# Four graph layers on one core: the key table and the late transfers are issued beside the counting by source, zeros are stored in long pieces, one-hots lie in pairs

## The chip, the core and the metric

One Trainium2 chip, one of its cores. The metric is the device time of one execution in microseconds (us), the median of three runs.

## What is computed

A graph of n = 12500 nodes with 64 features and e = 212500 edges, sorted by destination, goes through four layers. Each layer normalises the features, applies a ReLU, lets messages flow along the edges and adds the result to the features:

```python
edge_index = jnp.stack([src, dst])
h = relu(layernorm(x)); x = x + L0(h, adaptive_weight, edge_index)      # out-degree norm, sum by destination
h = relu(layernorm(x)); x = x + L1(h, edge_index, W1..W4, b1..b4)       # four graph convolutions
h = relu(layernorm(x)); x = x + L2(edge_index, edge_type, h, rel_embed, edge_weight)   # sum by source
h = relu(layernorm(x)); x = x + L3(h, src, dst, edge_attr, mlp weights)  # edge messages, sum by destination
```

Layer 0 weighs an edge by the inverse roots of how often its two ends occur as a source:

```python
deg = jax.ops.segment_sum(ones, row, num_segments=num_nodes)
deg_inv_sqrt = jnp.where(deg > 0, jax.lax.rsqrt(deg), jnp.zeros_like(deg))
edge_weight = deg_inv_sqrt[row] * deg_inv_sqrt[col]
```

## The kernel before, in words

The kernel is a sequence of stages, each a block of five instruction streams (TensorE, VectorE, ScalarE, GpSimd = POOL, SyncE = SP) that ends with a barrier of all five. The change touches the first four; behind them come the normalisations, six passes over the adjacency, the sum by source (`scatter_to_src`) and the messages (`sum_messages`), which stay as they are.

1. **`load_and_index` (L121 to L235).** The edges lie in tiles of 128 partitions x 1664: 208 groups (`k.groups`) of U = 8 edges a partition. SP loads sources and destinations (L157) and the weights of the layers (L159). VectorE makes from them the high and low digit of each source (node = high x 100 + low), a sort key and its digit per edge, and the last destination of each group (`k.tail`). SP stores keys and digits as two lines in HBM (L171, L172), waits until they have landed, and then issues three things on its one queue: the key table `key_rows`, 26608 overlapping rows of 128 keys, from HBM to HBM (L175); and the list `late` (L177), that is the edge weights `wgt` in 3 DMAs, padded copies of three edge lists, and zeros for the eight tables `scattered` that the sum by source will add into much later. A table takes three DMAs; the large one stores 12500 pieces of 256 bytes from a tile `zeros` of 128x64. Only when SP has issued all of it does its part of the block end.

2. **`count_src` (L238 to L298).** How often each node occurs as a source. For each of the 208 groups VectorE compares the digits of 8 edges with a row of numbers: one-hots of the high digit (125 columns) and of the low digit (100 columns), in float16, two buffers each. TensorE multiplies them, one matmul for each of the 8 edges (L283: 125 columns of weights, 100 moving), and adds all 1664 up in one bank. The one-hots of the 8 edges are interleaved: `(s n u)`, so that the columns of one edge lie 8 elements, 16 bytes, apart. The numbers are held in a tile `column`, each repeated U times (L258). ScalarE and VectorE take the inverse root.

3. **`prepare_chunks` (L301 to L419).** Finds where each span of 512 destinations begins in the key table. VectorE prepares two repeated rows of numbers (L334, and L336 from an iota of POOL), takes the tails apart (L337 to L344), and makes one-hots for 26 groups (L350, L351), laid out as in stage 2; TensorE counts them (L394). POOL then fetches rows of the key table by index (L320), having waited for `keys_spread`, and the keys are turned. A part of what the stage computes (`a_digit_i`, `a_digit_s`, `a_key_t` and others) lies in the tile `x`, whose features are loaded only later (L523).

4. **`build_adjacency` (L422 to L507).** Multiplies one-hots into a matrix of counts for each span and stores it. Here the one-hots already lie in pairs, `(s c n o)`: two edges next to each other, so that the columns of one edge are 2 elements, 4 bytes, apart (L454 to L457, L472).

Waits: `late_loaded` is waited for by SP in `place_windows`, behind stage 4, before anything reads the padded lists.

Of the kernel before, what the change touches and what calls it, by code (L numbers as in the profile page):

```python
# [26 lines left out]
ALU = mybir.AluOpType  # L27
# [3 lines left out]
P = 128  # L31
U = 8
# [11 lines left out]
ROW = 128  # L44
# [75 lines left out]

def load_and_index(nc, k, a):  # L121
# [5 lines left out]
    with nc.Block() as block:  # L127
# [26 lines left out]
        def _(sp):  # L154
# [19 lines left out]
            for j in range(2):  # L174
                sp.dma_start(k.key_rows[:, j * ROW:(j + 1) * ROW], bass.AP(k.key_line[j].tensor, k.key_line[j].offset, [[U, k.key_count], [1, ROW]])).then_inc(k.keys_spread, 16)  # L175
            for to, of in late:
                sp.dma_start(to, of).then_inc(k.late_loaded, 16)  # L177
# [60 lines left out]
def count_src(nc, k):  # L238

    digits, counted, copied, step, rooted = phase_sems(nc, k, "digits_ready", "counted", "digits_copied", "degree_step", "rooted")  # L240
    slot = lambda at: k.acc[:, at * P * U:(at + 1) * P * U].bitcast(F16).rearrange("p (s n u) -> p s n u", s=2, u=U)
    hi, lo = slot(0), slot(1)

    column = k.acc[:, 2 * P * U:2 * P * U + P * U // 2].bitcast(F16).rearrange("p (n u) -> p n u", u=U)
    hi_digit, lo_digit = (digit.bitcast(F16)[:, 0:k.groups * U] for digit in (k.src_i, k.dst_i))

    with nc.Block() as block:
# [48 lines left out]
        def _(act):  # L296
            act.wait_ge(step, 1)
            nc.scalar.activation(k.inv_s[:, :], k.inv_s[:, :], ACT.Sqrt).then_inc(rooted, 1)  # L298


def prepare_chunks(nc, k):  # L301
# [8 lines left out]
    with nc.Block() as block:  # L310
# [13 lines left out]
        def _(dve):  # L324
# [21 lines left out]
            for g in range(GU):  # L346
# [3 lines left out]
                nc.vector.tensor_tensor(hot_i[:, g % 2, :, :], k.a_col_part, k.a_digit_i[:, at].unsqueeze(1).to_broadcast([P, P, U]), ALU.is_equal)  # L350
                nc.vector.tensor_tensor(hot_s[:, g % 2, 0:S, :], k.a_col_part[:, 0:S, :], k.a_digit_s[:, at].unsqueeze(1).to_broadcast([P, S, U]),  # L351
# [38 lines left out]
        def _(pe):  # L390
            for g in range(GU):
                pe.wait_ge(digits, g + 1)
                for u in range(U):
                    ins = nc.tensor.matmul(k.ps[:, 0, 0:S], k.a_still[:, g % 2, :, u], k.a_moving[:, g % 2, 0:S, u],  # L394
# [27 lines left out]
def build_adjacency(nc, k):  # L422
# [6 lines left out]
    alike = lambda pair, n: pair.unsqueeze(1).to_broadcast([P, U // 2, n, 2])  # L429
    each = lambda edges, n: edges.rearrange("p (c o) -> p c o", o=2).unsqueeze(2).to_broadcast([P, U // 2, n, 2])  # L430
# [1685 lines left out]
def bass_four_graph_layers(  # L2116
# [32 lines left out]
    nb = n // m  # L2149
# [227 lines left out]
```

## Time and profile before

| what | value |
|---|---|
| median of three runs | 12875.77 us (12873.03 to 12878.04) |
| profiled execution, its own time | 12898.74 us |
| its span (first to last instruction) | 12896.7 us |
| TensorE busy | 10032.4 us, 78% |
| VectorE busy | 4216.6 us, 33% |
| POOL busy | 4501.1 us, 35% |
| mean granted clock of TensorE | 0.771 |
| HBM read and written | 1497.84 and 317.49 MB |

The busy shares are averages over stages with different limits. In the page's 40 slices (322 us each) TensorE is idle in the first and has 4 tenths in the second; the page's chain of waits follows the very end only. So the stages are read one by one, from the timeline, the windows and the groups of instructions, with times from the span's start. An SP row ("SPq") lists how long the queue was busy with issuing, not how long the data took. A busy TensorE row counts overlapping matmuls once; the length of one matmul is longer than the time from one to the next.

### The profile page before, as it was taken

Reading aid. Unit: us, or ns where it says so; the run is one execution under the profiler, and the core shown is the slowest. Engines: PE = TensorE matmul, PEld = TensorE weight load, DVE = VectorE, ACT = ScalarE, POOL = GpSimd, SP = SyncE. Lnnn points to the kernel's source line nnn. Section 1 sums busy time; section 2 is a strip of 40 time slices with the busy share of each in tenths; the row PEclk is TensorE's granted clock in tenths of the full one; section 3 lists DMA queues with packets and bytes.
Section 4 is the critical chain, followed back from the end, with each engine's and each line's share of the span. In section 5 each row is a group of like instructions: output and inputs, shape, how many; then the busy total and the mean of one; then the engine's idle time right before and its main releaser. Section 6 shows DMA issues by size and latency. Waiting matters only on the chain. (4 is left out here: it accounts for less than half of the span.)

```text
span 12896.7 us, 202664 instructions
## 1 busy us (share of the span) xinstructions
PE 10032.4 (78%) x79105; PEld 7787.2 (60%) x79105; DVE 4216.6 (33%) x5866; ACT 1664.1 (13%) x2557; POOL 4501.1 (35%) x3374
## 2 busy tenths in 40 slices
PE   0486657987998997998996888888888347777777
PEld 0484434654554564554566888888888336666666
DVE  0269982011001001001005455454555323333333
ACT  0006750001001001001001000000000011111112
POOL 0000000000000000000004888888888517777775
PEclk9996558998997998997995555555555558888889
DMA  8203445654665665664664555555555324444443
GB/s 136 52 9 144 196 182 158 197 167 148 199 182 153 197 195 163 196 184 144 199 196 106 121 121 117 121 117 120 119 119 121 89 91 119 117 119 117 119 119 89
DMA packets 1230366, 1792.56 MB, mean 139 GB/s; under 512 B 631408, under 2 KB 763882, under 8 KB 1225552
## 3 DMA queue, kind: packets, MB, share of 16 engines
q1 hardware_dynamic: 935617, 1618.86, 41.5%
q0 software_dynamic: 294320, 167.07, 9.8%
q8 instruction: 379, 6.21, 0.2%
q14 instruction: 50, 0.41, 0.0%
HBM read 1497.84 MB, written 317.49 MB: 141 GB/s over the span
## 5 line engine op out<-in xcount | busy, mean ns | idle before, releaser
L746 PE MATMUL ps<-tx 125*64 125x512 fp8e4 x36000 | 3928.7, 382 | 378.1 <-DMA tx<-pairs 297.1
L746 PEld LDWEIGHTS ps<-tx 125*64 125x64 bf16 x36000 | 2396.0, 111 | 1909.8 <-issue 429.8
L1538 POOL DMA_INDIRECT scattered<-work,tx x1664 | 2754.2, 1655 | 557.3 <-issue 500.7
L1594 PEld LDWEIGHTS ps<-rel_parts,acc 125*128 125x128 bf16 x19968 | 1669.9, 176 | 559.7 <-issue 314.8
L1594 PE MATMUL ps<-rel_parts,acc 125*128 125x64 bf16 x19968 | 1533.4, 248 | 525.3 <-DVE acc L1656 314.5
L1888 POOL DMA_INDIRECT tx<-u_table,idx_slot x1664 | 1682.7, 1011 | 682.4 <-issue 498.2
L627 POOL MEMSET acc<- 128x12800 f32 x3 | 32.3, 10764 | 5123.7 <-POOLq L1411 4874.3
L697 DVE SCALAR_TENSOR_TENSOR acc<-ps,acc 64x512 f32 x120 | 82.5, 688 | 3960.4 <-PE ps L746 3959.6
L1596 PE MATMUL ps<-tx 128*128 128x64 f32 x3328 | 1162.9, 451 | 0.0
L1942 PEld LDWEIGHTS ps<-tx 128*128 128x128 f32 x3328 | 862.5, 332 | 228.4 <-issue 195.4
L1940 PE MATMUL ps<-we,tx 128*128 128x512 f32 x832 | 551.5, 751 | 510.6 <-DVE tx L1981 510.2
L1596 PEld LDWEIGHTS ps<-tx 128*128 128x128 f32 x3328 | 945.6, 332 | 0.0
L1942 PE MATMUL ps<-tx 128*128 128x128 f32 x3328 | 817.5, 398 | 0.0
L472 PE MATMUL ps<-tx 128*128 128x201 f16 x3200 | 579.7, 354 | 267.7 <-DVE tx L457 267.7
L283 PE MATMUL ps<-acc 128*125 128x100 f16 x1664 | 381.2, 409 | 510.1 <-DVE acc L254 510.1
L1604 PE MATMUL ps<-tx 128*128 128x64 f32 x3328 | 752.4, 421 | 1.1 <-DVE tx L1684 1.1
L1604 PEld LDWEIGHTS ps<-tx 128*128 128x128 f32 x3328 | 729.8, 331 | 1.3 <-DVE tx L1684 1.3
L283 PEld LDWEIGHTS ps<-acc 128*125 128x125 f16 x1664 | 380.9, 325 | 510.1 <-DVE acc L254 510.1
L472 PEld LDWEIGHTS ps<-tx 128*128 128x128 f16 x3200 | 386.2, 132 | 460.9 <-issue 399.1
L1991 DVE TENSOR_TENSOR tx<-ps,tx 128x512 f32<-128x512 f32 x416 | 269.9, 687 | 1085.6 <-DMA tx<-u_table,idx_slot 1062.2
L1677 DVE TENSOR_SCALAR tx<-tx,part_f 128x8 int32<-128x8 f32 x208 | 53.0, 255 | 1448.2 <-POOLq L1537 1448.0
L1570 ACT COPY work<-ps 128x512 f32<-128x512 f32 x208 | 121.9, 586 | 2906.3 <-PE ps L1604 2906.3
(239 smaller groups left out, 7948.6 us busy)
## 6 DMA issues: line engine op xcount, KB each, us to landing
tx<-pairs SPq DMA_DIRECT2D x1200, 640.0 KB, 4.1
tx<-dst_pad SPq DMA_DIRECT2D x208, 512.0 KB
tx<-src_pad SPq DMA_DIRECT2D x208, 512.0 KB
more<-type_pad SPq DMA_DIRECT2D x208, 512.0 KB
tx<-in_dst SPq DMA_DIRECT2D x207, 512.0 KB
pairs<-acc SPq DMA_DIRECT2D x13, 6400.0 KB
pairs<-tx SPq DMA_DIRECT2D x12, 6400.0 KB, 16.8
tx<-pairs SPq DMA_DIRECT2D x100, 320.0 KB, 3.9
```

The costliest lines, as they stand in the source:

```text
L283: ins = nc.tensor.matmul(k.ps[0:M, 0, 0:NB], hi[:, s, 0:M, u], lo[:, s, 0:NB, u], start=first and u == 0, stop=last and u == U - 1, skip_g ...
L472: ins = nc.tensor.matmul(halves[:, 8 * (j % 2) + u, 0:2 * k.nb + 1], k.a_still_pairs[:, j % 2, u // 2, :, u % 2], k.a_moving_pairs[:, j % ...
L746: ins = nc.tensor.matmul(k.ps[64 * h:64 * h + 64, o, :], parts[:, part, at, :], k.pieces[slot][0:M, h, b, :], start=at + part == 0, stop=a ...
L1538: nc.gpsimd.indirect_dma_start(k.scattered[u][:, :], bass.IndirectOffsetOnAxis(k.s_idx[:, s, u:u + 1], 0), k.s_out[:, s, u, :], None, comp ...
L1570: nc.scalar.copy(k.s_out[:, s, :, :].rearrange("p u f -> p (u f)"), ps[:, 4 + s % 2, :]).then_inc(k.out_ready[s], 1)
L1594: nc.tensor.matmul(out, k.s_hot_type[:, o, c, :, u], k.rel_parts[:, c, 64 * q:64 * q + 64], start=c + q == 0, stop=False, skip_group_check ...
L1596: ins = nc.tensor.matmul(out, k.s_hot_t[:, o, :, u], k.s_win[:, o, :], start=False, stop=True, skip_group_check=True)
L1604: ins = nc.tensor.matmul(ps[:, 4 + o, 64 * u:64 * u + 64], k.s_same[:, o, u, :], k.s_msg[:, o, u, :], start=True, stop=True)
L1888: nc.gpsimd.indirect_dma_start(u_rows[:, s, u, :], None, k.u_table[:, :], bass.IndirectOffsetOnAxis(k.idx_slot[:, s, u:u + 1], 0)).then_in ...
L1940: nc.tensor.matmul(pre(o, h), ea_t[:, o, P * h:P * h + P], k.we[:, :], start=True, stop=False, skip_group_check=True)
L1942: ins = nc.tensor.matmul(pre(o, h)[:, P * q:P * q + P], hot_t[:, o, :, h * H + q], v_win[:, o, :], start=False, stop=q == H - 1, skip_grou ...
L1991: nc.vector.tensor_tensor(relu[:, o, h * H:h * H + H, :], pre(o, h).rearrange("p (q f) -> p q f", q=H), u_rows[:, s, h * H:h * H + H, :], ...
```

## The change

The 32 DMAs behind `keys_stored` move from the SP part of `load_and_index` to a new SP part in `count_src`; the large DMA of each zero fill reads the tile `x`, which POOL sets to zero in the first stage, in 125 pieces of 25.6 KB; VectorE waits for the late loads in `prepare_chunks` before it writes to anything that shares `x`. The one-hots of `count_src` and `prepare_chunks` take the layout of `build_adjacency`, and the repeated rows of numbers are made with 2 copies instead of 8, once, in `prepare_chunks`.

```diff
+def alike(pair, n):
+    return pair.unsqueeze(1).to_broadcast([P, U // 2, n, 2])
+
+def each(edges, n):
+    return edges.rearrange("p (c o) -> p c o", o=2).unsqueeze(2).to_broadcast([P, U // 2, n, 2])
...
 def load_and_index(nc, k, a):
...
         for table in k.scattered:
-            late += [(table[0:k.n, :].rearrange("(p b) f -> p b f", b=k.nb), k.zeros[0:k.m, :].unsqueeze(1).to_broadcast([k.m, k.nb, 64])),
+            late += [(table[0:k.n, :].rearrange("(p b) f -> p (b f)", b=k.nb), k.x_all[0:k.m, :]),
                      (table[k.n:k.n + P, :], k.zeros[:, :]), (table[k.n + P:k.n + P + 1, :], k.zeros[0:1, :])]
         k.late_loads = len(late)
+        k.late = late
...
             sp.wait_ge(keys_stored, 32)
-            for j in range(2):
-                sp.dma_start(k.key_rows[:, j * ROW:(j + 1) * ROW], bass.AP(...)).then_inc(k.keys_spread, 16)
-            for to, of in late:
-                sp.dma_start(to, of).then_inc(k.late_loaded, 16)
             sp.wait_ge(rest_loaded, 16 * (len(rest) + stored + len(diag)))
...
+            nc.gpsimd.memset(k.x_all[:, :], 0.0).then_inc(k.tables_zero, 1)
             pool.wait_ge(extremes, 1)
...
 def count_src(nc, k):
...
-    slot = lambda at: k.acc[:, at * P * U:(at + 1) * P * U].bitcast(F16).rearrange("p (s n u) -> p s n u", s=2, u=U)
+    slot = lambda at: k.acc[:, at * P * U:(at + 1) * P * U].bitcast(F16).rearrange("p (s c n o) -> p s c n o", s=2, c=U // 2, o=2)
...
-                    ins = nc.vector.tensor_tensor(out[:, s, 0:n, :], column[:, 0:n, :], digit[:, bass.ds(g * U, U)].unsqueeze(1).to_broadcast([P, n, U]),
-                                                  ALU.is_equal)
+                    ins = nc.vector.tensor_tensor(out[:, s, :, 0:n, :], alike(column[:, 0:n, :], n), each(digit[:, bass.ds(g * U, U)], n), ALU.is_equal)
...
-            nc.vector.tensor_copy(column, k.row_f[:, :].unsqueeze(2).to_broadcast([P, P, U])).then_inc(copied, 1)
+            nc.vector.tensor_copy(column, k.row_f[:, :].unsqueeze(2).to_broadcast([P, P, 2])).then_inc(copied, 1)
...
-                    ins = nc.tensor.matmul(k.ps[0:M, 0, 0:NB], hi[:, s, 0:M, u], lo[:, s, 0:NB, u], start=first and u == 0, stop=last and u == U - 1,
+                    ins = nc.tensor.matmul(k.ps[0:M, 0, 0:NB], hi[:, s, u // 2, 0:M, u % 2], lo[:, s, u // 2, 0:NB, u % 2], start=first and u == 0, stop=last and u == U - 1,
...
+        @block.sync
+        def _(sp):
+            for j in range(2):
+                sp.dma_start(k.key_rows[:, j * ROW:(j + 1) * ROW], bass.AP(...)).then_inc(k.keys_spread, 16)
+            sp.wait_ge(k.tables_zero, 1)
+            for to, of in k.late:
+                sp.dma_start(to, of).then_inc(k.late_loaded, 16)
 
 def prepare_chunks(nc, k):
...
-            hot_i, hot_s = k.a_still, k.a_moving
-            nc.vector.tensor_copy(k.a_col_part, k.row_f[:, :].unsqueeze(2).to_broadcast([P, P, U])).then_inc(tabled, 1)
+            hot_i, hot_s = k.a_still_pairs, k.a_moving_pairs
+            nc.vector.tensor_copy(k.a_part_pair, k.row_f[:, :].unsqueeze(2).to_broadcast([P, P, 2])).then_inc(tabled, 1)
             dve.wait_ge(iota_made, 1)
-            nc.vector.tensor_copy(k.a_col_key, k.a_iota.unsqueeze(2).to_broadcast([P, 2 * k.nb, U])).then_inc(tabled, 1)
+            nc.vector.tensor_copy(k.a_key_pair, k.a_iota.unsqueeze(2).to_broadcast([P, 2 * k.nb, 2])).then_inc(tabled, 1)
+            dve.wait_ge(k.late_loaded, 16 * k.late_loads)
             then(nc.vector.tensor_scalar(k.a_tail_s, k.tail[:, :], 1.0 / SPAN, -(SPAN - 1) / (2.0 * SPAN), ALU.mult, ALU.add))
...
 def build_adjacency(nc, k):
...
             nc.vector.memset(k.a_moving_pairs[:, :, :, 2 * k.nb, :], 1.0).then_inc(ones_set, 1)
-            nc.vector.tensor_copy(k.a_part_pair, k.row_f[:, :].unsqueeze(2).to_broadcast([P, P, 2])).then_inc(ones_set, 1)
-            nc.vector.tensor_copy(k.a_key_pair, k.a_iota.unsqueeze(2).to_broadcast([P, 2 * k.nb, 2])).then_inc(ones_set, 1)
-            dve.wait_ge(ones_set, 3)
...
-            pe.wait_ge(ones_set, 3)
+            pe.wait_ge(ones_set, 1)
```

Three places show what moves. The first is SP's queue from the storing of the keys on, before the change (the tiles are named as above; `key_line` holds the keys in HBM, `zeros` is the small tile of zeros):

```order
L171 DMA key_line<-acc 128x208x8
L172 DMA key_line<-acc 128x208x8
L175 DMA key_rows<-key_line 26608x128 x2
L177 DMA wgt<-in_edge_weight 128x207x8
L177 DMA wgt<-in_edge_weight 66x8
L177 DMA wgt<-in_edge_weight 1x4
L177 DMA src_pad<-in_src 20x10625
L177 DMA dst_pad<-in_dst 20x10625
L177 DMA type_pad<-in_edge_type 20x10625
L177 DMA scattered<-zeros 12500x1x64
```

Behind these rows stand the other 23 zero fills, and only then the branch that ends the block. With the change (its own line numbers):

```order
L182 DMA key_line<-acc 128x208x8
L183 DMA key_line<-acc 128x208x8
L137 UNCONDITIONAL_BRANCH
L307 UNCONDITIONAL_BRANCH
L310 DMA key_rows<-key_line 26608x128 x2
L313 DMA wgt<-in_edge_weight 128x207x8
L313 DMA wgt<-in_edge_weight 66x8
L313 DMA wgt<-in_edge_weight 1x4
L313 DMA src_pad<-in_src 20x10625
L313 DMA dst_pad<-in_dst 20x10625
L313 DMA type_pad<-in_edge_type 20x10625
L313 DMA scattered<-x 125x6400
```

The two branches, the end of the first block and the start of the second, now stand ahead of the key table, and the large fill has 125 rows of 6400 elements. The second place is VectorE at the head of the counting and in its first group, before:

```order
L258 CAST acc<-row_f 128x1024
L259 CAST tx<-tx 128x1664
L260 CAST tx<-tx 128x1664
L254 TENSOR_TENSOR acc<-acc,tx 128x1000
L254 TENSOR_TENSOR acc<-acc,tx 128x800
```

and with the change:

```order
L265 CAST acc<-row_f 128x256
L266 CAST tx<-tx 128x1664
L267 CAST tx<-tx 128x1664
L262 TENSOR_TENSOR acc<-acc,tx 128x4x250
L262 TENSOR_TENSOR acc<-acc,tx 128x4x200
```

The same five instructions stand there; the cast writes a quarter, and a one-hot is written in four runs of 250 and 200. The third place is VectorE at the head of the chunk stage, with the change and with what each instruction waits for:

```order
L338 UNCONDITIONAL_BRANCH [waits barrier_Pool_Activation_PE_DVE_SP_release]
L349 CAST tx<-row_f 128x256
L351 CAST tx<-work 128x400 [waits chunk_iota]
L353 TENSOR_SCALAR tx<-acc 128x208 [waits late_loaded]
L354 TENSOR_SCALAR tx<-tx 128x208 [waits chunk_step]
```

The wait for the late loads is new and stands ahead of the first step on the tails (L337 before); the two casts were of 1024 and 1600 columns.

## Rows read from the trace of the kernel before

**Rows 1.** Timeline of SP's queue, 60 to 512 us: start, length (us), line, transfer.

```profile
101.89 45.88 SPq L175 DMA_DIRECT2D key_rows<-key_line  x2
147.82 62.30 SPq L177 DMA_DIRECT2D wgt<-in_edge_weight  x3
...
212.77 292.96 SPq L177 DMA_DIRECT2D scattered<-zeros  x24
```

**Rows 2.** Timeline of all engines, 420 to 512 us.

```profile
506.25 0.69 DVE L258 CAST acc<-row_f 128x1024 f16<-128x1024 f32 x1 [444.76 <-PEq L127]
...
510.07 2.15 PE L283 MATMUL ps<-acc 128*125 128x100 f16 x8 [510.07 <-DVE acc L254]
```

**Rows 3.** Windows: busy PE, PEld, DVE, ACT, POOL, then clock, DMA share, GB/s.

```profile
102.00:190.00 88.00, 0.00 (x0) 0.00 (x0) 0.00 (x0) 0.00 (x0) 0.00 (x0) 1.00 1.05 291
...
222.00:505.00 283.00, 0.00 (x0) 0.00 (x0) 0.00 (x0) 0.00 (x0) 0.00 (x0) 1.00 0.40 91
1915.00:1937.00 22.00, 0.00 (x0) 0.00 (x0) 2.75 (x4) 0.00 (x0) 0.00 (x0) 0.50 0.31 135
...
1350.00:1400.00 50.00, 34.41 (x192) 22.91 (x192) 50.00 (x72) 36.78 (x48) 0.00 (x0) 0.57 0.30 131
1400.00:1450.00 50.00, 35.03 (x191) 23.52 (x192) 50.00 (x72) 37.42 (x48) 0.00 (x0) 0.53 0.61 262
...
7000.00:7200.00 200.00, 176.33 (x1689) 174.26 (x1688) 103.95 (x144) 21.44 (x28) 168.92 (x102) 0.50 0.58 121
...
11000.00:11200.00 200.00, 153.00 (x739) 129.43 (x737) 66.10 (x99) 31.59 (x79) 153.17 (x154) 0.91 0.41 120
```

**Rows 4.** Groups by form, 510 to 892 us: busy us, mean ns, idle before.

```profile
L283 PE MATMUL ps<-acc 128*125 128x100 f16 x1664 | 381.2, 409 | 510.1 <-DVE acc L254 510.1
...
L254 DVE TENSOR_TENSOR acc<-acc,tx 128x1000 f16<-128x1000 f16 x207 | 140.5, 679 | 137.9 <-PE ps L283 137.9
L254 DVE TENSOR_TENSOR acc<-acc,tx 128x800 f16<-128x800 f16 x208 | 118.1, 568 | 0.0
```

**Rows 5.** Timeline of TensorE at the head of the adjacency stage, 1046 to 1058 us.

```profile
1048.64 1.52 PE L472 MATMUL ps<-tx 128*128 128x201 f16 x8 [0.58 <-DVE tx L457]
1050.91 0.91 PE L472 MATMUL ps<-tx 128*128 128x201 f16 x8 [0.75 <-DVE tx L457]
```

**Rows 6.** Timeline at the head of the chunk stage, 860 to 1010 us.

```profile
902.43 0.99 DVE L336 CAST tx<-work 128x1600 f16<-128x1600 int32 x1 [6.83 <-POOL work L314]
903.34 0.26 DVE L337 TENSOR_SCALAR tx<-acc 128x208 f32<-128x208 f32 x1
```

**Rows 7.** DMA issues of the whole run: count, KB each, us to landing.

```profile
pairs<-tx SPq DMA_DIRECT2D x12, 6400.0 KB, 16.8
```

**Rows 8.** The page's groups: a memset of POOL in the later stages.

```profile
L627 POOL MEMSET acc<- 128x12800 f32 x3 | 32.3, 10764 | 5123.7 <-POOLq L1411 4874.3
```

**Rows 9.** Waits, 0 to 1700 us: who waited for whom, in total, times, longest.

```profile
POOL base L185 <- DVE more L217: 36.6, 1, 36.6
```

**Rows 10.** Groups by form, 400 to 1700 us: chunk stage loads, adjacency one-hots.

```profile
L455 DVE TENSOR_TENSOR tx<-tx,x 128x1600 f16<-128x1600 f16 x320 | 311.6, 974 | 0.0
...
L411 PEld LDWEIGHTS ps<-x,acc 128*125 128x125 f16 x100 | 21.6, 309 | 25.0 <-DVE acc L382 25.0
```

**Rows 11.** Timeline of TensorE in the sum by source, 7000 to 7030 us.

```profile
7009.69 3.62 PE L1604 MATMUL ps<-tx 128*128 128x64 f32 x16
7013.10 0.91 PE L1594 MATMUL ps<-rel_parts,acc 125*128 125x64 bf16 x12
```

**Rows 12.** Timeline of TensorE in the messages, 11000 to 11030 us.

```profile
11005.30 1.93 PE L1942 MATMUL ps<-tx 128*128 128x128 f32 x8
11007.07 1.02 PE L1940 MATMUL ps<-we,tx 128*128 128x512 f32 x2
...
11009.71 1.95 PE L1952 MATMUL ps<-work,tx 128*128 128x128 f32 x16
11011.49 0.38 PE L1934 MATMUL ps<-ident,tx 128*128 128x128 f32 x2
```

More of the change, by code:

```diff
@@ L173, in _ @@
             sp.wait_ge(keys_stored, 32)
-            for j in range(2):
-                sp.dma_start(k.key_rows[:, j * ROW:(j + 1) * ROW], bass.AP(k.key_line[j].tensor, k.key_line[j].offset, [[U, k.key_count], [1, ROW]])).then_inc(k.keys_spread, 16)
-            for to, of in late:
-                sp.dma_start(to, of).then_inc(k.late_loaded, 16)
             sp.wait_ge(rest_loaded, 16 * (len(rest) + stored + len(diag)))
@@ L240, in count_src @@
     digits, counted, copied, step, rooted = phase_sems(nc, k, "digits_ready", "counted", "digits_copied", "degree_step", "rooted")
-    slot = lambda at: k.acc[:, at * P * U:(at + 1) * P * U].bitcast(F16).rearrange("p (s n u) -> p s n u", s=2, u=U)
+    slot = lambda at: k.acc[:, at * P * U:(at + 1) * P * U].bitcast(F16).rearrange("p (s c n o) -> p s c n o", s=2, c=U // 2, o=2)
     hi, lo = slot(0), slot(1)
-    column = k.acc[:, 2 * P * U:2 * P * U + P * U // 2].bitcast(F16).rearrange("p (n u) -> p n u", u=U)
+    column = k.acc[:, 2 * P * U:2 * P * U + P].bitcast(F16).rearrange("p (n o) -> p n o", o=2)
     hi_digit, lo_digit = (digit.bitcast(F16)[:, 0:k.groups * U] for digit in (k.src_i, k.dst_i))
@@ L298, in _ @@
             nc.scalar.activation(k.inv_s[:, :], k.inv_s[:, :], ACT.Sqrt).then_inc(rooted, 1)
+        @block.sync
+        def _(sp):
+            for j in range(2):
+                sp.dma_start(k.key_rows[:, j * ROW:(j + 1) * ROW], bass.AP(k.key_line[j].tensor, k.key_line[j].offset, [[U, k.key_count], [1, ROW]])).then_inc(k.keys_spread, 16)
+            sp.wait_ge(k.tables_zero, 1)
+            for to, of in k.late:
+                sp.dma_start(to, of).then_inc(k.late_loaded, 16)
 def prepare_chunks(nc, k):
@@ L349, in _ @@
                     dve.wait_ge(counted, g - 1)
-                nc.vector.tensor_tensor(hot_i[:, g % 2, :, :], k.a_col_part, k.a_digit_i[:, at].unsqueeze(1).to_broadcast([P, P, U]), ALU.is_equal)
-                nc.vector.tensor_tensor(hot_s[:, g % 2, 0:S, :], k.a_col_part[:, 0:S, :], k.a_digit_s[:, at].unsqueeze(1).to_broadcast([P, S, U]),
+                nc.vector.tensor_tensor(hot_i[:, g % 2, :, :, :], alike(k.a_part_pair, P), each(k.a_digit_i[:, at], P), ALU.is_equal)
+                nc.vector.tensor_tensor(hot_s[:, g % 2, :, 0:S, :], alike(k.a_part_pair[:, 0:S, :], S), each(k.a_digit_s[:, at], S),
                                         ALU.is_equal).then_inc(digits, 1)
@@ L393, in _ @@
                 for u in range(U):
-                    ins = nc.tensor.matmul(k.ps[:, 0, 0:S], k.a_still[:, g % 2, :, u], k.a_moving[:, g % 2, 0:S, u],
+                    ins = nc.tensor.matmul(k.ps[:, 0, 0:S], k.a_still_pairs[:, g % 2, u // 2, :, u % 2], k.a_moving_pairs[:, g % 2, u // 2, 0:S, u % 2],
                                            start=g == 0 and u == 0, stop=g == GU - 1 and u == U - 1, skip_group_check=True)
@@ L428, in build_adjacency @@
     halves = k.ps.rearrange("p b (h c) -> p (b h) c", h=2)
-    alike = lambda pair, n: pair.unsqueeze(1).to_broadcast([P, U // 2, n, 2])
-    each = lambda edges, n: edges.rearrange("p (c o) -> p c o", o=2).unsqueeze(2).to_broadcast([P, U // 2, n, 2])
     def over_spans(eng, body):
@@ L2234, in bass_four_graph_layers @@
         half = lambda v, at, size: cut(v, at, size // 2).bitcast(F16)
-        k.a_col_key = half(k.tx, 0, 2 * nb * U).rearrange("p (n u) -> p n u", u=U)
-        k.a_col_part = half(k.tx, 800, P * U).rearrange("p (n u) -> p n u", u=U)
-        k.a_moving = half(k.tx, 1312, 2 * (2 * nb + 1) * U).rearrange("p (s n u) -> p s n u", s=2, u=U)
-        k.a_still = half(k.tx, 2920, 2 * P * U).rearrange("p (s n u) -> p s n u", s=2, u=U)
         k.a_moving_pairs = half(k.tx, 1312, 2 * (2 * nb + 1) * U).rearrange("p (s c n o) -> p s c n o", s=2, c=U // 2, o=2)
@@ L2285, in bass_four_graph_layers @@
         k.keys_spread = ctx.enter_context(nc.semaphore("keys_spread"))
+        k.tables_zero = ctx.enter_context(nc.semaphore("tables_zero"))
         k.late_loaded = ctx.enter_context(nc.semaphore("late_loaded"))
```

## The prediction

> **What bounds the kernel now.** The kernel is a row of stages, each closed by a barrier, so I read the first 900 us alone. First the timeline of SyncE's queue. SP has stored the sort keys at 101.89 us, then issues the key table (45.88 us of issuing), the edge weights (62.30) and 24 zero fills (292.96), and is done at 212.77 + 292.96 = 505.73 [rows 1]. The counting by source begins on VectorE 0.52 us later, at 506.25 [rows 2]; its own inputs were finished before the keys could be stored. From 102 to 506 us no compute engine does anything: the windows show only transfers, 291 GB/s for the key table, then 91 GB/s at a DMA share of 0.40 while the tables are zeroed in 256-byte pieces [rows 3]. The stage is bound by SP's issuing, and that is bound by the transfers.
>
> Next the counting itself. TensorE is busy in 381.2 us for 1664 matmuls, 229.1 ns each, without a gap; VectorE needs 679 + 568 ns for the two one-hots of a group and idles 137.9 us in total, released by TensorE [rows 4]. So TensorE bounds it: 8 x 229 = 1.83 us a group against some 1.2. Its clock needs care: the windows print 1.00 for everything ahead of 1050 us, but eight matmuls of the next stage take 1.52 us at 1048.64 and 0.91 at 1050.91 [rows 5]. There are two levels only, so the slower burst, under the same printed 1.00, ran at 1.2 GHz; and as no change is recorded before, I take the counting to run at 1.2 GHz too.
>
> What follows the counting is the chunk stage: a cast that waits for POOL's iota ends some 10 us behind it, and the first step on the tails starts at 903.34 [rows 6]. All later stages are unchanged, so I price everything by how much earlier that step starts.
>
> **The change part by part.** Sums are against the profiled execution's own time, 12898.7 us (its span is 2 us less). The three timed runs have a median of 12875.8, 23 us or 0.18% less; I take a saving off both alike. Less than 0.2%, some 26 us, I call no change.
>
> *Key table and late transfers behind the count.* Their 2 + 3 + 3 + 24 = 32 DMAs leave the first block. SP then ends it when the keys have landed, at 101.89, and with the same 0.52 us the counting begins at 102.4 instead of 506.25: **-403.8 us**. The engines that wait there are all five, so nothing else holds the start. The DMAs are now issued beside the counting, and the block's barrier needs SP's last issue. Their order on the queue is the old one, so at the worst (nothing gained by long pieces) SP is done at 506 again.
>
> *Long zero pieces.* Ahead of the fill nothing changes: it begins at 222 us as now. Each of eight tables is 3.2 MB. Bounds from rows: the old fill, 91 GB/s, 35 us a table [rows 3]; the load of x, the same 125 pieces of 25.6 KB in the other direction, 135 GB/s at a share of 0.31, five of sixteen engines, so 24 us [rows 3]; a store of 6.55 MB on all sixteen in 16.8 us [rows 7], which is 24.4 GB/s an engine, 122 on five, 26 us. I take 25 us, since shape and direction are each shown by one of the last two: 222 + 8 x 25 = 422 us. At 35 it would be 505. The waits for the late loads in the chunk stage therefore cost nothing as long as VectorE comes to them after 422 (the forecast is 467, below); behind that wait are the tail steps, the one-hots of 26 groups, and TensorE and POOL after them. The cover is gone from 30.6 us a table, (467 - 222) / 8.
>
> *Zeroing x on POOL.* Half of the 128x12800 memset of 10764 ns [rows 8], 5.4 us, right behind POOL's two iotas. POOL waits 36.6 us there for the extremes [rows 9], which hides it; uncovered it would cost 5.4.
>
> *One-hots in pairs.* VectorE: in the adjacency stage the same layout makes 1600 elements in 974 ns, 0.61 an element, against 0.68 and 0.71 for 1000 and 800 here [rows 4, 10]. No loss, and nothing gained, as it waits for TensorE. TensorE: neighbouring columns of weights now lie 4 bytes apart, not 16. What that gives must be bounded. At granted clock 0.50, 16 loads of 128 contiguous 4-byte columns with short matmuls start from 7009.69 to 7013.10, 213 ns each [rows 3, 11], 1.67 ns a column, so 208 for 125. The chunk stage's 125-column loads 200 bytes apart, with one moving column, take 21.6 us / 100 = 216 [rows 10]. Above, 229 if the spacing is not what costs. A loss is excluded by rows 11: at 4 bytes nothing runs slower than at wide spacing. I take 210, near the load with the same spacing: 1664 x 19.1 ns = **-31.8 us** (0 to -35). The group is then 1.68 us, still above VectorE's 1.2.
>
> That this stage now runs beside transfers should cost nothing: in the adjacency stage VectorE issues 72 instructions in 50 us at 131 GB/s and 72 at 262 [rows 3].
>
> *Smaller casts.* The column of 1024 becomes 256 (0.69 us now, rows 2), that of 1600 becomes 400 (0.99, rows 6), and two casts leave the adjacency stage's head: together **-2 us**, estimated from those lengths.
>
> Sum: 403.8 + 31.8 + 2 = 437.6. The first step on the tails moves from 903.3 to about 467 us; profiled time 12461, timed 12875.8 - 437.6 = **12438 us**.
>
> **Rivals.**
> 1. *The layout does nothing for TensorE.* For it: the 216 ns load was far apart and only 13 ns shorter, and had one moving column. Against it: in the message stage, at a clock of 0.91, eight loads 32 bytes apart start from 11005.30 to 11007.07, 221 ns each, and sixteen contiguous ones from 11009.71 to 11011.49, 111 each [rows 3, 12]. The Trainium skill (Advanced Engine Details and Errata, SBUF Cachelines) says that an access which meets a new 16-byte line each time is slowed, and that two hits a line avoid it; the trace agrees, and far more at the upper clock than at the lower. Time: 12438 + 31.8 = 12470. Chance 0.20.
> 2. *The fill stays slow.* At 35 us a table the last zeros land at 505; VectorE waits 38 us longer, or, if SP is held in issuing until then as now, the block closes at 506 and the tails start 10 us later, at 516: 12438 + 38 to 49, 12476 to 12487. For it: the fill uses the same five engines before and after; against it: the load of x. Chance 0.08.
> 3. *TensorE stops being the bound.* If loads fall to the 111 ns of the upper clock [rows 12], whether because the clock rises as the stream gets denser or because the load does, a group costs VectorE's 1.2 us, the count ends near 102.4 + 5 + 250 = 357, and the transfers bind: the tails start at 405 to 435 instead of 467, so 12376 to 12406. For it: TensorE is busy without a gap. Against it: it was so for 381 us and the clock did not rise; in the scatter stage it is busy 176 of 200 us at 0.50 [rows 3]. The Trainium skill (TensorE: Matmul & The Clock Gate, LDWEIGHTS) puts a load at its columns divided by 1.2 in ns, 104 for 125; by that rule this case holds and the time is about 12391. The trace agrees at the upper clock (111 for 128, rows 12) and not at the lower (213, rows 11), where the counting runs. Chance 0.06.
> 4. *Slower: the long pieces go through one DMA engine.* The destination is now one unbroken run per table; if it were taken as a single row, one engine would carry it. At 135 / 5 = 27 GB/s a table takes 119 us, the fill ends at 222 + 948 = 1170 and VectorE waits for it: 12438 + 703 = 13141. It decides (slower than before) from (905 - 222) / 8 = 85 us a table. Against it: the load of x, whose source is just such a run, had a share of 0.31, not 0.06 [rows 3]. Chance 0.02.
>
> **How the numbers follow.** The forecast has 0.63, the rivals 0.20, 0.08, 0.06 and 0.02, with 0.01 for what I don't see. The forecast's own bounds are 12435 to 12442; run to run adds 3. The range takes in rivals 1 and 2 and the near end of 3: 12405 to 12488. Faster by over 0.2%: all but rival 4 and the unseen, 0.97; no change 0.01; slower 0.02. The sign is safe because the worst case of the same transfers at the old speed still starts the tails near 516 instead of 903.
>
> **What would show it.** In the profile after: the count's column cast at about 102.4 us; SP's fills issued within some 20 us of 215, not 293 (if they are, the pieces are long); the windows behind 222 us at 120 to 140 GB/s and zero by 435; the count's matmuls at 1664 x 210 ns, 350 us in all; VectorE idle before each group some 0.5 us instead of 137.9 / 207 = 0.67; the first tail step at 467 us, released by POOL's iota or nothing, not by a DMA. Wrong if that step is released by late transfers (2, 3 or 4), if a matmul still takes 229 ns (1) or 110 to 150 (3), or if any stage from the adjacency on changes its length by more than a few us.

## The result and the profile after the change

The changed kernel takes 12380.24 us (median of 4 runs, 12373.33 to 12398.95) against 12874.4 for the kernel before (4 runs, 12872.79 to 12878.04): ratio 0.9618, 95% interval [0.9601, 0.9635], a saving of 494 us where 437.6 were forecast. The time lies below the range. The profiled execution took 12380.8 us, its span 12378.6.

The timeline of SP's queue after the change (start, length of issuing, line, transfer), against [rows 1]:

```profile
102.31 44.70 SPq L310 DMA_DIRECT2D key_rows<-key_line  x2
...
212.63 0.46 SPq L313 DMA_DIRECT2D scattered<-x  x1
...
344.81 2.27 SPq L313 DMA_DIRECT2D scattered<-x  x1
347.12 22.29 SPq L313 DMA_DIRECT2D scattered<-zeros  x2
```

Issuing the last long fill takes 2.27 us, but the two small DMAs behind it take 22.29, and SP is done only at 347.12 + 22.29 = 369.4. The timeline of all engines at the head of the counting, against [rows 2], and from its end to the first step on the tails, against [rows 6]:

```profile
102.34 0.29 DVE L265 CAST acc<-row_f 128x256 f16<-128x256 f32 x1 [40.83 <-PEq L137]
...
105.76 2.17 PE L290 MATMUL ps<-acc 128*125 128x100 f16 x16 [105.76 <-DVE acc L262]
...
361.05 1.17 DVE L262 TENSOR_TENSOR acc<-acc,tx 128x1000 f16<-128x1000 f16 x2 [0.24 <-PE ps L290]
362.27 1.09 PE L290 MATMUL ps<-acc 128*125 128x100 f16 x8 [0.31 <-DVE acc L262]
363.40 0.26 DVE L277 TENSOR_SCALAR inv_s<-ps 125x100 f32<-125x100 f32 x1 [1.18 <-PE ps L290]
...
371.40 0.29 DVE L349 CAST tx<-row_f 128x256 f16<-128x256 f32 x1 [6.31 <-PEq L102]
378.76 0.37 DVE L351 CAST tx<-work 128x400 f16<-128x400 int32 x1 [7.07 <-POOL work L329]
420.53 0.27 DVE L353 TENSOR_SCALAR tx<-acc 128x208 f32<-128x208 f32 x1 [41.40 <-DMA scattered<-zeros]
```

The count begins at 102.34 us as forecast (102.4), but ends at 363.4, over 90 us earlier than forecast. VectorE is then ready for the tails at 379 and waits 41.40 us for the last zeros: the transfers have become the bound of this stretch, the very wait that was to cost nothing. The windows (PE, PEld, DVE, ACT, POOL, then clock, DMA share, GB/s), against [rows 3]:

```profile
222.00:260.00 38.00, 33.30 (x249) 28.64 (x248) 34.24 (x62) 0.00 (x0) 0.00 (x0) 1.00 0.31 132
...
300.00:350.00 50.00, 43.44 (x321) 37.26 (x322) 45.19 (x82) 0.00 (x0) 0.00 (x0) 1.00 0.32 135
```

The fill runs at 132 to 135 GB/s and a share of 0.31, which is five of sixteen engines. The groups by form, 100 to 480 us, against [rows 4]:

```profile
L290 PE MATMUL ps<-acc 128*125 128x100 f16 x1664 | 225.9, 309 | 137.5 <-DVE acc L262 134.1
...
L262 DVE TENSOR_TENSOR acc<-acc,tx 128x1000 f16<-128x1000 f16 x208 | 141.3, 679 | 21.5 <-PE ps L290 18.2
L262 DVE TENSOR_TENSOR acc<-acc,tx 128x800 f16<-128x800 f16 x208 | 118.2, 568 | 0.0
```

TensorE no longer runs without a gap. From 105.76 to 363.4 the count takes 257.6 us, 1.24 us a group, where it was 381.2, 1.83 a group. Inside a group the matmuls start 107 ns apart (the first two some 147). Both engines now wait for each other, VectorE 0.24 us and TensorE 0.31 us every second group. The bursts at the head of the adjacency stage and the loads ahead of it (timeline of TensorE, 515 to 560 us), against [rows 5, 10], are what they were:

```profile
515.50 21.71 PE L427 MATMUL ps<-x,acc 128*125 128x1 f16 x100 [24.59 <-DVE acc L398]
...
544.53 1.52 PE L483 MATMUL ps<-tx 128*128 128x201 f16 x8 [0.58 <-DVE tx L468]
546.64 0.91 PE L483 MATMUL ps<-tx 128*128 128x201 f16 x8 [0.58 <-DVE tx L468]
```

The first step on the tails moved from 903.34 to 420.53 us, 482.8 earlier. The medians say 494, with an interval of 470 to 514; the 11 us between lie inside it. The spans of the two profiled executions differ by more, 518.1 us. Nearly all of the rest lies in stages that the change leaves alone: from the first instruction of the adjacency stage to the end, the trace before shows 11872.4 us and the one after 11838.8; the sum by source alone, up to the first instruction of the stage behind it, went from 3332.6 to 3315.5. In the profiles of all other runs the same stretch took 11846 to 11876 us, 11870.9 in e2_probe, so no run shows that the change shortened it; why this one execution was short is open.

### The profile page after: what moved, and what is told of

Read it like the earlier page. It is cut to its first block and busy times, and to the rows that moved or that the text cites. A ratio compares the mean times of both kernels' runs of the same rounds, so it can differ in the third digit from the quotient of the medians.

```text
span 12378.6 us, 202663 instructions
## 1 busy us (share of the span) xinstructions
PE 9863.1 (80%) x79105; PEld 7587.5 (61%) x79105; DVE 4215.6 (34%) x5864; ACT 1661.5 (13%) x2557; POOL 4476.3 (36%) x3375
## 5 line engine op out<-in xcount | busy, mean ns | idle before, releaser
L1951 PEld LDWEIGHTS ps<-we,tx 128*128 128x128 f32 x832 | 153.5, 230 | 546.5 <-issue 502.8
L1676 DVE TENSOR_TENSOR tx<-tx,acc 128x1024 f32<-128x1024 int32 x208 | 435.1, 2092 | 17.8 <-PE ps L1615 17.8
```

What stands on the lines that cost most here:

```text
L1676: nc.vector.tensor_tensor(k.s_same[:, o, :, :], k.s_src[:, o, :, :].rearrange("p e u -> p u e"), k.s_src_f[:, tiles].unsqueeze(2).to_broad ...
L1951: nc.tensor.matmul(pre(o, h), ea_t[:, o, P * h:P * h + P], k.we[:, :], start=True, stop=False, skip_group_check=True)
```

## The experiments

The table has all runs with what the conclusions rest on: ns from the start of one matmul to the next inside a group of the count, start of the first tail step in the profile, how much earlier that is than 903.3, and the time. Where a kernel was timed four times, the saving of its median against the kernel before, timed beside it, and the 95% interval (from the ratio) stand behind. "Once" is a single execution, from which no saving is read.

| run | ns | tail step, us | earlier by | time, us | saving of the medians |
|---|---|---|---|---|---|
| after | 107 | 420.5 | 482.8 | 12380.24 | 494 (470 to 514) |
| e1_interleaved | 229 | 499.1 | 404.2 | 12489.3 | 403 (375 to 418) |
| e2_probe | 107 | 421.4 | 481.9 | 12414.17 once | |
| e3_weights_pairs | 180 | 437.4 | 465.9 | 12426.48 once | |
| e4_moving_pairs | 229 | 498.5 | 404.8 | 12482.51 once | |
| e5_quads | 117 | 418.6 | 484.7 | 12396.55 once | |
| e6_fill128 | 107 | 374.5 | 528.9 | 12360.64 | 528 (509 to 550) |
| e7_layout_alone | 107 | 778.6 | 124.7 | 12774.16 | 115 (97 to 139) |
| e8_short_pieces | 107 | 515.5 | 387.9 | 12476.9 | 395 (375 to 416) |
| e9_fill128_four | 107 | 340.0 | 563.3 | 12338.29 | 551 (527 to 568) |
| e10_widths | 107 | 422.2 | 481.1 | 12404.03 once | |
| e11_new_weights | 107 | 420.3 | 483.0 | 12400.7 once | |
| e12_columns | 107 | 422.9 | 480.4 | 12407.26 once | |

The shift of the tail step lies inside the interval of the medians in every timed run, so that step is a fair measure of each edit. In the changed kernel, e2_probe, e5_quads and the last three runs it waits for the late zeros, so there it says nothing of the count.

**Layout or clock: e1_interleaved and e2_probe.** The first is the changed kernel with the count's one-hots 16 bytes apart again; both have eight extra matmuls of 128x201 behind the last group, as a gauge of the clock.

```diff
-    slot = lambda at: ... s=2, c=U // 2, o=2)
-    hi, lo = slot(0), slot(1)
+    slot = lambda at, o: ... s=2, c=U // o, o=o)
+    HI, LO = 8, 8
+    hi, lo = slot(0, HI), slot(1, LO)
...
+            for _ in range(8):
+                nc.tensor.matmul(k.ps[:, 7, 0:201], column[:, 0:P, 0], probe[:, :, 0], start=True, stop=True, skip_group_check=True)
```

> The changed kernel with the counting's one-hots laid out as before (columns of one edge 16 bytes apart), and eight extra matmuls of 128x201 float16 right behind the last group as a probe of the clock (their result goes to a bank that nobody reads; 1.5 us at the lower clock, 0.9 at the upper, as in the adjacency stage). Theory A (the spacing costs, the clock stays low): matmuls 229 ns apart as before, counting 381 us, so it ends near 487 us and the transfers are no longer waited for; the first step on the tails near 500 us, 12375 to 12385 + 80 = 12455 to 12465; probe 1.5 us. Theory B (in the changed kernel the clock rises): the same here, since nothing is denser than before.

> The changed kernel and the same eight probe matmuls right behind the last group. Theory A (a load of 125 two-byte columns 4 bytes apart takes about 1 cycle of 1.2 GHz a column, 104 ns and a little; the clock stays low): probe 1.5 us, 168 ns from one to the next. Theory B (the clock rose in the counting, so loads that would take 210 ns take 105): probe 0.9 us, 90 to 95 ns from one to the next.

The timeline of TensorE at the end of the count in e1_interleaved:

```profile
487.74 1.53 PE L307 MATMUL ps<-tx,acc 128*128 128x201 f16 x8
```

and in e2_probe:

```profile
362.17 1.09 PE L290 MATMUL ps<-acc 128*125 128x100 f16 x8 [0.31 <-DVE acc L262]
363.07 1.54 PE L303 MATMUL ps<-tx,acc 128*128 128x201 f16 x8
```

The gauge takes 1.53 and 1.54 us, as the slow burst of [rows 5], 168 ns from one to the next: 1.2 GHz in both, the lower level. So the clock did not rise: at one level of the clock, the layout alone takes a matmul from 229 to 107 ns. VectorE's first step on the tails in e1_interleaved:

```profile
499.13 0.26 DVE L360 TENSOR_SCALAR tx<-acc 128x208 f32<-128x208 f32 x1
```

That is near the 500 us expected. The time is 24 us above the 12455 to 12465 expected; the kernel before, timed beside it, was 18 us slower than in the first comparison.

**Which operand: e3_weights_pairs, e4_moving_pairs, e5_quads.** The layout edit of e1_interleaved with other spacings and without the gauge: weights in pairs and moving columns 16 bytes apart (`HI, LO = 2, 8`), the reverse (`8, 2`), and both in fours, 8 bytes apart (`4, 4`).

> The changed kernel with only the weights (high digit, 125 columns) in pairs; the moving one-hots (low digit, 100 columns) lie 16 bytes apart again. If the load of the weights is what the spacing costs: matmuls about as fast as in the changed kernel, 225 us busy, counting 257 us. If it is the reading of the moving operand: 229 ns each, 381 us. If both pay: between, 150 to 200 ns.

> The changed kernel with only the moving one-hots in pairs; the weights lie 16 bytes apart again. If the load of the weights is what the spacing costs: 215 to 229 ns a matmul, 358 to 381 us. If it is the moving operand: about as fast as the changed kernel, counting 257 us.

> The changed kernel with the counting's one-hots laid out in fours: the columns of one edge lie 8 bytes apart, two of them in each stretch of 16 bytes. If what costs is that each column begins a new 16 bytes (then two in a stretch are enough): 107 ns from one matmul to the next, as in pairs, counting 257 us. If the cost grows with the distance: between the 107 ns of 4 bytes and the 229 ns of 16, some 150 ns, counting 320 us.

The row of the count in the groups by form, of e3_weights_pairs:

```profile
L294 PE MATMUL ps<-acc 128*125 128x100 f16 x1664 | 319.0, 365 | 106.3 <-DVE acc L265 106.3
```

of e4_moving_pairs:

```profile
L294 PE MATMUL ps<-acc 128*125 128x100 f16 x1664 | 381.1, 428 | 106.3 <-DVE acc L265 106.3
```

of e5_quads:

```profile
L294 PE MATMUL ps<-acc 128*125 128x100 f16 x1664 | 242.6, 315 | 129.7 <-DVE acc L265 120.7
```

Busy without a gap, the first is 319.0 / 1664 = 192 ns with its group ends, 180 inside a group; the second 229. At 16 bytes each operand alone costs about 1.8 ns a column: 125 weights make 229, 100 moving columns 180. Both together make 229 as well (e1_interleaved), so the load runs beside the moving columns and the longer of the two shows. Bringing the weights alone closer together would have saved 62 us of TensorE's time, the moving columns alone nothing. Two columns in 16 bytes nearly suffice: 117 ns, nearer to the 107 than to the 150 of the two theories. These three kernels have no gauge, so their clock level is not read but taken to be the same; e4_moving_pairs has the 229 ns of e1_interleaved, whose gauge reads 1.2 GHz.

**The stages apart: e7_layout_alone.** Both layouts as in the change, but transfers and the 256-byte fill in the first block, as before.

```diff
+            for j in range(2):
+                sp.dma_start(k.key_rows[:, j * ROW:(j + 1) * ROW], bass.AP(...)).then_inc(k.keys_spread, 16)
+            for to, of in late:
+                sp.dma_start(to, of).then_inc(k.late_loaded, 16)
...
-        @block.sync
```

> The layouts of the change alone; key table, late transfers and short zero fills stay in the first block. The counting starts at 506 us as before and takes 258 us instead of 381, since nothing else bounds it there; the first step on the tails at 780 instead of 903: 123 us less, and one or two for the casts, ratio to the kernel before 0.990. If the gain in the changed kernel needed the earlier start, less.

VectorE's first step on the tails in e7_layout_alone:

```profile
778.62 0.26 DVE L348 TENSOR_SCALAR tx<-acc 128x208 f32<-128x208 f32 x1
```

The layout is worth 124.7 us by itself, and the rest without it (e1_interleaved) 404.2. Together that is 528.9, but the change gave 482.8: **46.1 us are lost where the two meet.** The next run finds them.

**The fill: e6_fill128 and e8_short_pieces.** The first cuts each table into 128 pieces of 25,000 bytes instead of 125 of 25,600; the second goes back to 256-byte pieces, all else as in the change.

```diff
-            late += [(table[0:k.n, :].rearrange("(p b) f -> p (b f)", b=k.nb), k.x_all[0:k.m, :]),
+            wide = k.n * 64 // P
+            late += [(table[0:k.n, :].rearrange("r f -> (r f)").rearrange("(p w) -> p w", w=wide), k.x_all[:, 0:wide]),
```

> The changed kernel with each zero fill cut into 128 pieces of 25,000 bytes instead of 125 of 25,600. Theory (125 rows leave the fill on five of sixteen DMA engines, which is why the step on the tails waits 41 us): DMA share near 1 and 300 to 390 GB/s, a table in 8 to 11 us, the last zeros before 320 us; SP is done long before the counting ends at 363, and the first step on the tails comes some 16 us behind it, at 380 instead of 420.5: 40 us less than the changed kernel, ratio to the kernel before near 0.958. Rival (the fill is bound by the store to HBM or by SP's issuing, not by the number of engines): 130 to 140 GB/s again and no change.

> This kernel is the changed one with the zero fill in the 256-byte pieces of the kernel before (same place, behind the count in program order). Theory (the fill's form sets when the late transfers end): as before, SP's issue of the 256-byte tables takes some 293 us from 213, to about 506, and the tables run at 71 us each to about 515; the count still ends near 363, so VectorE waits 363 to about 506 for SP to close the block and the first tail step starts at 506 to 517, some 90 to 96 us later than in the changed kernel; time 12470 to 12477. Rival (the tables' time hides behind other work of the tail): the first tail step moves but the later stages take it up, and the time stays within 30 us of the changed kernel's 12380.

The windows of e6_fill128, columns as above:

```profile
222.00:240.00 18.00, 15.84 (x119) 13.62 (x119) 16.15 (x29) 0.00 (x0) 0.00 (x0) 1.00 1.01 429
...
280.00:300.00 20.00, 17.46 (x130) 14.85 (x128) 18.08 (x33) 0.00 (x0) 0.00 (x0) 1.00 0.07 29
```

and VectorE's timeline behind its count:

```profile
363.43 0.26 DVE L278 TENSOR_SCALAR inv_s<-ps 125x100 f32<-125x100 f32 x1 [1.19 <-PE ps L291]
...
366.66 0.29 DVE L350 CAST tx<-row_f 128x256 f16<-128x256 f32 x1 [1.54 <-PEq L102]
374.17 0.37 DVE L352 CAST tx<-work 128x400 f16<-128x400 int32 x1 [7.22 <-POOL work L330]
374.46 0.26 DVE L354 TENSOR_SCALAR tx<-acc 128x208 f32<-128x208 f32 x1
```

The share of 1.01 means that all sixteen DMA engines work, at 429 GB/s where 300 to 390 were expected, and the zeros are down before 300 us. The count ends at the same 363.4, the block closes 4.7 us earlier than after the change (366.66 against 371.40, since SP is no longer late), and the tail step waits for POOL's iota alone: 374.46, 46.1 earlier, just what was missing. The Trainium skill (DMA: Bandwidth & Descriptors, Why a DMA increments its semaphore by 16 and not by 1) gives a transfer the largest number of engines, up to 16, that divides the outer dimension of both its sides; by that, 125 rows get 5 and 128 get 16. The shares of 0.31 and 1.01 agree.

SP's timeline in e8_short_pieces:

```profile
212.71 293.00 SPq L313 DMA_DIRECT2D scattered<-zeros  x24
```

and VectorE's:

```profile
507.69 0.29 DVE L349 CAST tx<-row_f 128x256 f16<-128x256 f32 x1 [142.93 <-PEq L102]
515.18 0.37 DVE L351 CAST tx<-work 128x400 f16<-128x400 int32 x1 [7.20 <-POOL work L329]
515.47 0.26 DVE L353 TENSOR_SCALAR tx<-acc 128x208 f32<-128x208 f32 x1
```

SP holds the block open until 505.7, as rival 2's second case said. Long pieces are thus worth 94.9 us in this kernel, and none of it is hidden.

**Why 107 ns: e10_widths, e11_new_weights, e12_columns.** The forecast took 210 from a load of 128 four-byte columns at the same spacing. These three kernels put short bursts of matmuls behind the last group of the count, where the gauge found the lower clock.

> This kernel is the changed one with five bursts of extra matmuls behind the last group of the count, into an unused bank: 8 of 128x201 in two-byte elements (the gauge of the clock: 168 ns apart at 1.2 GHz, 84 at 2.4), 16 with 128 columns of weights in two-byte elements 4 bytes apart and 64 moving columns, 16 with 128 columns of weights in four-byte elements, contiguous, and 64 moving columns, 16 of these with 16 moving columns, and the gauge again. Theory (at one spacing and one clock the width of the element decides: a four-byte column takes two steps of the clock, a two-byte column one): second burst 107 ns a matmul, third 213, fourth 213 as well, since the load binds and not the moving columns. Rival A (in the sum by source the four-byte moving columns bound, not the load): third burst 213, fourth well below, near 107. Rival B (the spacing of 4 bytes costs the same for both widths, and what made the count fast is something else in its stream): second burst near 213. If the gauge behind reads 84 instead of 168 the clock rose within the bursts, and the last ones are read at the other level. Time within 20 us of the changed kernel, since the bursts end long before the late transfers.

TensorE's timeline in e10_widths:

```profile
364.48 0.80 PE L305 MATMUL ps<-tx,acc 128*128 128x64 f16 x16
365.12 3.76 PE L307 MATMUL ps<-tx 128*128 128x64 f32 x32
368.71 4.28 PE L309 MATMUL ps<-tx 128*128 128x16 f32 x32
372.83 1.51 PE L311 MATMUL ps<-tx,acc 128*128 128x201 f16 x8
```

A four-byte matmul is two instructions in the trace. The two-byte burst ran at 54 ns and, in its second half, at 30: TensorE had run without a gap through the gauge, and the clock rose to its upper level. Both are far below the theory's 107, but the weights of this burst never changed. The four-byte instructions with 64 moving columns start 112 ns apart (32 from 365.12 to 368.71), at the upper level. With 16 moving columns the trace shows the same 111 to 112, and 213 for the last ones, behind the fall of the clock (from 372 us on the granted clock is 0.50, and the gauge behind takes 1.51 us, the lower level). So the load binds, and rival A falls. The time was expected within 20 us of the changed kernel; the single execution was 24 us longer.

> In e10_widths the burst in two-byte elements used the same weights sixteen times and ran at 54 ns, then 30, its 64 moving columns, so it timed no new load. This kernel is the changed one with four shorter bursts behind the last group of the count, in each of which the weights change from matmul to matmul: 8 of 128 weight columns in two-byte elements, 4 bytes apart, with 64 moving columns; a gauge of 4 with 201 moving columns (168 ns apart at 1.2 GHz, 84 at 2.4); 4 matmuls with 128 contiguous columns of four-byte weights and 64 moving columns (two instructions each); the gauge again. Theory (the width of the element decides): first burst 107 ns a matmul, as many as the columns of the load; the four-byte burst 213 an instruction at 1.2 GHz, 111 at 2.4. Rival (the load of two-byte columns is hidden whatever the weights, and the count's 107 ns is its 100 moving columns and something on top): first burst near 54. Time within 30 us of the changed kernel.

TensorE's timeline in e11_new_weights:

```profile
362.99 0.25 PE L305 MATMUL ps<-tx,acc 128*128 128x64 f16 x1
...
363.37 0.24 PE L305 MATMUL ps<-tx 128*128 128x64 f16 x1
...
363.58 0.37 PE L307 MATMUL ps<-tx 128*128 128x201 f16 x1
363.75 0.37 PE L307 MATMUL ps<-tx,acc 128*128 128x201 f16 x1
...
364.08 1.85 PE L309 MATMUL ps<-tx 128*128 128x64 f32 x8
365.73 0.38 PE L311 MATMUL ps<-tx,acc 128*128 128x201 f16 x1
```

Eight matmuls start from 362.99 to 363.37, 53 to 54 ns apart behind the first although every load is new, at 1.2 GHz (the gauge: 170 ns from 363.58 to 363.75). So the theory that the element's width alone decides fell: 128 two-byte columns load in at most 54 ns, 125 of the count take 107. The four-byte burst takes 213 an instruction inside it.

> The changed kernel with five bursts behind the last group of the count, all with two-byte weights that change from matmul to matmul and with 64 moving columns 4 bytes apart: 8 with 125 columns of weights 4 bytes apart, 8 with 128 columns 4 bytes apart, 4 with 125 columns 16 bytes apart, 4 with 128 columns 16 bytes apart, then a gauge of 4 with 201 moving columns (168 ns apart at 1.2 GHz, 84 at 2.4). Theory (a load of 125 columns takes one step a column, and a full load of 128 two-byte columns is a faster kind; the spacing of 16 bytes costs both): 107 ns, 53 (its moving columns), 229, and for the fourth something between 53 and 229 that no row so far shows. Rival (the first burst of e11_new_weights was fast because of what went ahead of it or because 64 moving columns are fewer than 100, not because of 128 columns): the first burst is near 53 too, and the count's 107 ns is not its load.

```diff
+            for j in range(8):
+                nc.tensor.matmul(k.ps[0:M, 7, 0:64], pairs[j % 2][:, 0:M, 0], probe[:, 0:64, 0], start=True, stop=True, skip_group_check=True)
+            for j in range(8):
+                nc.tensor.matmul(k.ps[:, 7, 0:64], pairs[j % 2][:, 0:P, 0], probe[:, 0:64, 0], start=True, stop=True, skip_group_check=True)
```

TensorE's timeline in e12_columns:

```profile
363.11 0.29 PE L305 MATMUL ps<-tx,acc 128*125 128x64 f16 x1
...
363.64 0.29 PE L305 MATMUL ps<-tx 128*125 128x64 f16 x1
363.75 0.24 PE L307 MATMUL ps<-tx,acc 128*128 128x64 f16 x1
...
364.12 0.24 PE L307 MATMUL ps<-tx 128*128 128x64 f16 x1
364.17 1.08 PE L309 MATMUL ps<-tx 128*125 128x64 f16 x4
365.07 0.42 PE L311 MATMUL ps<-tx 128*128 128x64 f16 x4
365.30 0.36 PE L313 MATMUL ps<-tx,acc 128*128 128x201 f16 x1
```

With the same moving columns and clock, and weights that are new each time: 125 columns at 4 bytes 107 ns (363.11 to 363.64, five matmuls), 128 columns 53 (363.75 to 364.12, seven). At 16 bytes 125 columns take 229 inside the burst, and 128 take some 59 (365.07 to 365.30, four; single ones 53 to 63). The rival is out: the count's 107 ns is its load of 125 columns. The Trainium skill (TensorE: Matmul & The Clock Gate, Weight-path perf modes) says that a weight load is of a faster kind when it has 128 columns and is not FP32. The bursts agree: 53 ns for 128 two-byte columns, 107 for 125, and 213 for 128 four-byte ones in e11_new_weights. The rule of the Trainium skill that the prediction cites (TensorE: Matmul & The Clock Gate, LDWEIGHTS), columns divided by 1.2 in ns, gives 104 for 125. The count's 107 agrees with it, and that at the lower clock.

**A faster version: e9_fill128_four.** The fill of e6_fill128, and four buffers of one-hots instead of two.

```diff
...
-    hi, lo = slot(0), slot(1)
+    hi, lo = slot(0), slot(8192)
...
-            with dve.Fori(1, k.groups // 2) as i:
-                for s in range(2):
-                    g = 2 * i + s
-                    dve.wait_ge(counted, g - 1)
+            with dve.Fori(1, k.groups // 4) as i:
+                for s in range(4):
+                    g = 4 * i + s
+                    dve.wait_ge(counted, g - 3)
...
```

> The 128-piece fill and four buffers of one-hots instead of two in the counting. Theory (with two buffers VectorE waits some 0.23 us in every second group for TensorE, which in turn waits for VectorE): VectorE runs through at 1.13 us a group, the counting takes 235 instead of 258 us, the first step on the tails at 357: 63 us less than the changed kernel, ratio near 0.9565. Rival (VectorE's own pace with its loop is 1.24 us a group): as the 128-piece fill alone.

Groups by form of e9_fill128_four:

```profile
L263 DVE TENSOR_TENSOR acc<-acc,tx 128x1000 f16<-128x1000 f16 x208 | 152.7, 734 | 0.0
...
L263 DVE TENSOR_TENSOR acc<-acc,tx 128x800 f16<-128x800 f16 x208 | 130.6, 628 | 0.0
```

VectorE has no idle time left: the count takes 223.6 us, 1.075 a group, and the tail step starts at 340.0, both better than the 1.13 and 357 expected. The lengths of the two instructions add up to more than 1.075 us because in the trace each starts before the one ahead of it has ended. Its time of 12338.29 us, ratio 0.9575 [0.9559, 0.9591], beats both kernels. Against the 12360.64 of e6_fill128 the median is 22 us less, and all four executions lie below all four of that run; the tail step moved by 34.

## Why the prediction was wrong, by its steps

**The start of the count: right.** 403.8 us forecast, 506.25 - 102.34 = 403.9 found.

**One-hots in pairs: the step that failed.** "I take 210, near the load with the same spacing": the term was -31.8 us and measured 381.2 - 257.6 = -123.6. The row it was taken from [rows 11] shows four-byte weights: 213 ns for 128 columns at 1.2 GHz, 1.7 ns a column, where the count's two-byte ones take 107 for 125, 0.86 a column. The spacing was matched and the kind of element was not. The second row, 216 ns for 125 columns 200 bytes apart [rows 10], matched the element and the number of columns and not the spacing. The far end of the range, -35 us, thus came from a load of another kind, and the truth lay far beyond it. One row of the prediction's own could have warned: eight matmuls of the adjacency stage, two-byte and in pairs, take 1.52 us at the lower clock [rows 5], at most 190 each, and the trace shows 168. (With 128 columns that is the faster load of e12_columns, so it would have been a warning and not a price.)

**VectorE: no loss, right, but no longer waiting for TensorE alone.** The one-hots still take 679 and 568 ns. With 107 ns a matmul, VectorE's own time and the handing over of two buffers set 1.24 us a group; e9_fill128_four shows 1.075 without the wait. The prediction's 1.2 us, near 679 + 568 ns, was therefore too long for VectorE alone, and that it came near the 1.24 measured is in part luck.

**Long pieces: the end right, the cost wrong.** The zeros were forecast to land at 422, 25 us a table, and released the tail step at 420.5; (420.5 - 222) / 8 = 24.8. That the waits for the late loads "cost nothing as long as VectorE comes to them after 422" was a condition, and with the count's end at 363 it no longer held. SP "within some 20 us of 215" was also wrong: it is done at 369.4, which keeps the block open for 4.7 us more. Together these are the 46.1 us that e6_fill128 gains.

**POOL's memset, the casts, the compute beside transfers: right as far as seen.** The one-hots' 679 and 568 ns are those of [rows 4], now beside transfers. POOL's wait for the extremes fell by the 5.4 us of the memset, from 36.6 [rows 9] to 31.2 us (waits, 0 to 1700 us):

```profile
DVE tx L353 <- DMA scattered<-zeros: 41.4, 1, 41.4
...
POOL base L193 <- DVE more L225: 31.2, 1, 31.2
```

The new sum is 403.9 + 123.6 - 46.1 = 481.4, and with 1 to 2 us for the casts it meets the 482.8 of the tail step.

**Later stages unchanged: not shown by this profile.** The prediction's last sign of being wrong, a later stage that changes its length by more than a few us, did appear: the sum by source is 17 us shorter in the profile after. In e2_probe, with the same stages, it took 3337.4 us, 5 more than before, so the profile's difference is put down to the execution and not to the change; it is no part of the sum above.

**The case that came true was rival 3**, given 0.06 and 12376 to 12406 us: TensorE stops being the bound and the transfers take over. Of its two causes it was the load and not the clock (e2_probe). Its chance was low because the four-byte row was read as evidence against the rule for the load; e11_new_weights and e12_columns show that two-byte loads behave otherwise. Rival 1 fell with e1_interleaved, rival 2 is what e8_short_pieces shows, and rival 4 fell with the share of 0.31.

## What to carry to other kernels

Price a weight load from a row of the same element size, the same number of columns and the same spacing; if a row matches in one of these only, keep both ends in the range. When a term may be several times its size, ask what bounds next: here a wait that was "free" by 45 us became the end of the stage. Count the rows of a DMA and the columns of a load: 125 instead of 128 cost a factor of three in bandwidth in one place and of two in load time in another.

## What the runs showed of the hardware that was not expected

- Loads at 1.2 GHz, two-byte: 125 columns 107 ns at 4 bytes and 229 at 16 (e12_columns); 128 columns at most 53 at 4 bytes and some 59 at 16. With unchanged weights, 64 moving columns took 54 too (e10_widths), so the 53 may be the moving columns and the load shorter still. With both operands at 8 bytes a matmul took 117 (e5_quads, without a gauge of the clock). Whether the count gains from 128 columns of weights was not tried; in e9_fill128_four VectorE bounds it.
- Moving columns 16 bytes apart cost too: 180 ns for 100 (e3_weights_pairs, without a gauge of the clock).
- Two small DMAs issued behind a long fill on five engines hold SP 19 to 22 us from the third table on; behind one on sixteen (e6_fill128) at most 8.5.
